# One load of four registers for a batch's columns in a graph kernel

## The edit

Before, each pair's column is read by a load of its own, placed in the queue ahead of the table operation that precedes the pair's addition. Now one call at the head of the batch reads the four neighbouring values into four registers; the additions use one register each. The values, the range given for them and all other operations stay.

```diff
-            def column(p):
-                return dve.value_load(ring_col[0:1, bass.ds(p, 1)], min_val=0, max_val=RING - 1)
+            def columns(g):
+
+                _, at = nc.values_load_multi_w_load_instructions(ring_col[0:1, bass.ds(4 * g, 4)], engines=(mybir.EngineType.DVE,),
+                                                                 min_val=0, max_val=RING - 1)
+                return at
...
-                    at = column(4 * g)
+                    at = columns(g)
                     if more:
                         lanes(g + 1, s)
-                    add(4 * g, 0, at)
-                    at = column(4 * g + 1)
+                    add(4 * g, 0, at[0])
                     if more:
                         tiles(g + 1, s)
                         third(g + 1, s)
-                    add(4 * g + 1, 1, at)
-                    at = column(4 * g + 2)
+                    add(4 * g + 1, 1, at[1])
                     if more:
                         places(g + 1, s, 0)
-                    add(4 * g + 2, 2, at)
-                    at = column(4 * g + 3)
+                    add(4 * g + 2, 2, at[2])
                     if more:
                         places(g + 1, s, 1)
-                    add(4 * g + 3, 3, at)
+                    add(4 * g + 3, 3, at[3])
```

## The computation

```python
x = _layernorm(x + _L0_gnn_ref(x, L0_gnn_weight, L0_gnn_bias, src, dst), axis=-1)
x = _layernorm(x + _L1_gnn_ref(x, edge_index, edge_weight, ...), axis=-1)
x = _layernorm(x + _L2_gnn_ref(x, edge_index, ...), axis=-1)
x = _layernorm(x + _L3_gnn_ref(x, edge_index, edge_attr_96, ...), axis=-1)
# inside: the aggregation of layers 0 to 2
out = jax.ops.segment_sum(msg, dst_a, num_segments=n)
```

## Baseline

| what | value |
|---|---|
| time, median of 3 | 2649.49 us (2645.73 to 2651.6) |
| profiled execution's own time | 2659.13 us |
| its span | 2657.2 us |
| VectorE (DVE) busy, whole span | 1638.0 us, 62% |
| VectorE busy, 60 to 700 us | 576.09 of 640.00 us |
| ScalarE (ACT) busy, 60 to 700 us | 534.30 us |
| TensorE (PE) busy, 60 to 700 us | 504.99 us |
| granted TensorE clock, 60 to 700 us | 0.95 |

### One profiled run, no edit

The page is one execution under the profiler, slowest core; times in us unless marked ns, Lnnn a source line. Parts: engine busy times, 40 slices in busy tenths (PEclk is TensorE's granted clock), DMA queues, the critical chain, the costliest instruction groups (busy, mean ns, idle before and its releaser), DMA issues. The chain is left out here.

```text
span 2657.2 us, 51083 instructions
## 1 busy us (share of the span) xinstructions
PE 2093.9 (79%) x15146; PEld 1790.5 (67%) x15146; DVE 1638.0 (62%) x3530; ACT 808.4 (30%) x2595; POOL 947.2 (36%) x864
## 2 busy tenths in 40 slices
PE   2878787777679999999989667777777777777773
PEld 1545444444358999999868367767777777777772
DVE  8999888889834111144232466766766667667666
ACT  5888788888712000011121300100101000010100
POOL 0122121121100000000000067777777777777771
PEclk9999999999879999999989567777777777767775
DMA  1456565556767888878556176666665665666651
GB/s 49 66 95 98 86 98 86 92 89 95 104 177 283 290 289 290 291 284 298 189 168 216 44 201 174 170 170 172 170 172 167 174 173 165 177 172 173 165 141 37
DMA packets 239453, 435.15 MB, mean 164 GB/s; under 512 B 141721, under 2 KB 157946, under 8 KB 229562
## 3 DMA queue, kind: packets, MB, share of 16 engines
q1 hardware_dynamic: 200503, 353.76, 48.5%
q0 software_dynamic: 38784, 79.48, 11.5%
HBM read 367.31 MB, written 65.83 MB: 163 GB/s over the span
## 5 line engine op out<-in xcount | busy, mean ns | idle before, releaser
L2161 POOL DMA_INDIRECT attention_windowed_vkv<-kv_dram,ttention_windowed_vsrc x808 | 821.2, 1016 | 246.8 <-issue 242.6
L642 ACT ACTIVATE add_edges_hot_lo<-add_edges_hot_lo,add_edges_parts 128x128 bf16<-128x128 bf16 x1616 | 489.3, 387 | 106.1 <-DVE add_edges_hot_lo L750 106.0
L2222 PE MATMUL attention_windowed_vps_s<-attention_windowed_hot,attention_windowed_vmsg 128*104 128x128 f32 x1616 | 319.2, 361 | 249.5 <-DVE attention_windowed_vmsg L2281 248.8
L680 PE MATMUL add_edges_ps_pair<-add_edges_hot,add_edges_hot_lo 128*128 128x300 bf16 x2424 | 458.6, 300 | 0.0
L2222 PEld LDWEIGHTS attention_windowed_vps_s<-attention_windowed_hot,attention_windowed_vmsg 128*104 128x104 f32 x1616 | 270.4, 235 | 276.5 <-DVE attention_windowed_vmsg L2281 243.0
L1173 PE MATMUL graph_layers_acc<-graph_layers_w_tab,graph_layers_g 125*96 125x125 f32 x3750 | 417.7, 270 | 0.0
L1173 PEld LDWEIGHTS graph_layers_acc<-graph_layers_w_tab,graph_layers_g 125*96 125x96 f32 x3750 | 406.6, 163 | 0.0
L674 PE MATMUL add_edges_ps_pair<-add_edges_hot,add_edges_hot_lo 128*128 128x300 bf16 x808 | 245.2, 304 | 160.7 <-DVE add_edges_strip L777 121.5
L2183 ACT ACTIVATE attention_windowed_vmsg<-ttention_windowed_vscore 128x32 f32<-128x32 f32 x202 | 46.3, 229 | 973.4 <-DVE ttention_windowed_vscore L2277 959.3
L777 DVE TENSOR_TENSOR add_edges_strip<-add_edges_strip,add_edges_ps_pair 128x600 f32 x404 | 312.9, 774 | 6.7 <-PE add_edges_ps_pair L680 6.5
L2211 PE MATMUL attention_windowed_vps_e<-attention_windowed_vwe,attention_windowed_vattr 97*128 97x96 f32 x1616 | 300.0, 350 | 21.1 <-DVE attention_windowed_hot L2263 21.1
(11 more groups left out here) (222 smaller groups left out, 2180.2 us busy)
## 6 DMA issues: line engine op xcount, KB each, us to landing
graph_layers_w_tab<-w_blocks SPq DMA_DIRECT2D x75, 1562.5 KB
graph_layers_c_tab<-c_blocks SPq DMA_DIRECT2D x75, 800.0 KB, 4.6
attention_windowed_vdrow<-dstf_dram SPq DMA_DIRECT2D x202, 256.0 KB
w_blocks<-add_edges_strip SPq DMA_DIRECT2D x25, 1562.5 KB, 17.5
attention_windowed_vattr<-in_attr_T SPq DMA_DIRECT2D x202, 192.0 KB
c_blocks<-add_edges_counts SPq DMA_DIRECT2D x25, 800.0 KB, 15.7
attention_windowed_vkv<-kv_dram,ttention_windowed_vsrc POOLq DMA_INDIRECT x808
ttention_windowed_q_rows<-q_dram SPq DMA_DIRECT2D x202, 48.0 KB
```

What stands on the lines that cost most here:

```text
L642: done = nc.scalar.activation(hot_lo[s][:, 1 + part, j, :], hot_lo[s][:, 0, j, :], ACT.Copy, scale=parts[:, part, bass.ds(g * G + j, 1)])
L680: last = nc.tensor.matmul(out[:, 1, 0:PLACES], hot_lo[s][:, 1 + part, e, :], hot[s][:, e, :], start=m == 0 and part == 0, stop=m == 1 and ...
L2161: nc.gpsimd.indirect_dma_start(out=kv[s][:, k, :], out_offset=None, in_=kv_dram, in_offset=bass.IndirectOffsetOnAxis(ap=src4[s][:, k:k + 1 ...
L2222: last = nc.tensor.matmul(ps_s[s % 2][:], msg[s][:, k, :], hot[s][:, k, :], start=k == 0, stop=k == Q4 - 1)
```

## Forecast, written ahead of the run

VectorE's own instruction stream was taken to bound the stage that adds edges into the strip. 0.65 us saved in each of 25 rounds, 16 us, from 2649.5 gave 2633.5 us, 8 times in 10 between 2617 and 2650.

## On the chip

Slower: a run takes 2.2% more time than it did.

The change made the kernel slower: 2706.0 us median of 8 runs (2701.29 to 2710.9) against 2648.99 us (2644.09 to 2655.4), a ratio of 1.0218 with a 95% interval of 1.0203 to 1.0232.

The account below looks back on a forecast made before the run.

Parts of the forecast that it names:

- Where the stage is bound, in VectorE's own instruction stream: Stage adding edges into the strip, 60 to 700 us: VectorE bounds it, waiting mainly for its own instruction stream, 27.0 us before lanes.
- What the removal of three loads a batch saves: Batches behind a round's end, queue empty: 0.65 us of the 0.97 us excess saved in each of 25 rounds, 16 us.
- May grow somewhat because four registers have to be filled: Wait before the lanes comparison, 1.10 us behind a round's end: stays, may grow somewhat with four registers filled instead of one.
- In a dense batch they are hidden: Dense batch, 5.84 us with operations back to back: the register loads and their addresses are hidden there.
- The way to end slower: Wide load and range checks serial before lanes: 1.10 us doubles in 25 rounds, 27 us more, about 2659 us; slower 0.11.

## Looking back

### Why the prediction was wrong

The prediction was 2633.5 us with 0.66 for faster; 2706.0 us was measured, 2.2% slower than before. The loss lies in the first large stage, which adds the edges into the strip in 101 batches, four to a round.

The main cause: the one load brought all four range assertions (that each value lies in the range given for it) into one gap of VectorE's queue, ahead of the lanes comparison, VectorE's first table operation of a batch, where they take about 1.1 us one after another in each of 101 batches. VectorE's idle time there rose from 28.4 to 98.5 us. With the assertions left out the kernel took 2624.01 us, and with the same 404 assertions spread over the four gaps 2628.1 us; both keep the one load of four registers.

- **Where the stage is bound, in VectorE's own instruction stream: right.** In every kernel measured the end of the last addition moved with the idle time of VectorE, to within 8 us, and the rest of the kernel kept its 1932 to 1941 us.
- **What the removal of three loads a batch saves: near in size, its reason not borne out.** The prediction took 16 us, 0.65 us in each of 25 rounds, from the batch behind a round's end, because the queue runs on empty there. Before places and tiles, the other comparisons of a batch, 21.3 us of idle time went to zero; 15.7 us of it had stood in batches behind a round's end and 4.6 us in the third batch of a round. It goes with long loads: 20.3 us of it stood right behind a load of 0.5 us or more. The kernel before has 98 such loads among 404, the changed one has one among 101. One load with the assertions left in their four places gained 22.6 us against the kernel before.
- **"May grow somewhat because four registers have to be filled": the step that failed.** The prediction saw that the wait before the lanes comparison might grow, and put that at nothing in its sum. Filling four registers is not what costs: 343 ns against 307 ns for a single one, at the median. The four assertions do. Behind a round's end the wait went from 1.12 to 1.91 us in the mean of 24 batches, 19.0 us in all; with the assertions left out it was 0.80 us.
- **"In a dense batch they are hidden": true, but for the long loads, of one load in a gap, and wrongly carried over to four assertions in one.** A dense batch is one inside a round. Before, an undisturbed load with its assertion took 0.7 us of the queue in a gap and was hidden, because an addition was running or still to run meanwhile. After, in one dense batch, the head takes about 1.7 us, from 391.06 us to the start of the lanes comparison at 392.78 us; the last addition ended at 392.20 us, so 1.14 us were hidden and 0.58 us showed. With the four single loads of the kernel before all moved to the head and 1.14 us hidden, about 3.0 us of head leave 1.9 us, and 1.85 us was measured. So the 77 batches that the prediction took as free cost more than the 24 behind a round's end: idle time before the lanes comparison rose from 1.4 to 52.5 us in them, 51.1 us of the 70.1 us.
- **The way to end slower: the mechanism was named, and its price was put too low.** The prediction named a serial wide load with range assertions on its four values, doubling 1.10 us in 25 rounds, and put 2659 us on it with 0.11 for slower. The doubling behind a round's end was nearly right (1.12 to 1.91 us). What was missing is again the other 77 batches.

The profile before could have given this: the queue's own records for the load's line list 404 assertions and register operations of 190 ns at the median, beside loads of 307 ns. So it isn't true that such instructions have no rows of their own: asked for the line, the trace lists them. The prediction read only engine rows, where such work shows as "issue", and took load and assertion as one piece that the change divides by four. It divides the loads alone.

### What to carry to other kernels

Here work of the queue that no row of the engine shows (register loads, range assertions) was free as long as it fitted under what was already queued in that gap, 1.14 us in a dense batch of the changed kernel; when such work is merged, ask what stays at one per value and where it now stands. Look at the queue's own records of the line before summing. The best of both was one load of four registers with each assertion kept beside its use (2628.1 us), or no assertions where the range is proven by how the value is made (2624.01 us).

### What the runs showed of the hardware

The length of a register load varied threefold, 297 to 968 ns in the kernel before, along with traffic of the DMA engines. Two stretches of the kernel in which the four single loads of a batch were all moved to its head (2891.08 us), by the records of the queue's loads, first 268.5 to 275.2 us, then 399.6 to 402.5 us:

```profile
L770 DVEq TENSOR_LOAD <-add_edges_ring_col x4: 327/901/920, 270.4 to 273.7; - x4
```

```profile
L770 DVEq TENSOR_LOAD <-add_edges_ring_col x4: 299/300/315, 399.7 to 401.9; - x4
```

and the busy times in those two stretches (us, the engines, TensorE's granted clock, DMA share, GB/s):

```profile
270.30:275.10 4.80, 0.28 (x3) 0.00 (x0) 0.00 (x0) 0.00 (x0) 0.00 (x0) 0.86 0.99 166
399.30:402.60 3.30, 2.52 (x21) 1.51 (x20) 1.45 (x4) 3.17 (x9) 0.08 (x1) 1.00 0.00 0
```

With DMA busy (share 0.99) three of the four loads took about 0.9 us each, with no DMA (0.00) all took 0.30 to 0.32 us; the compute engines were all but idle in the first stretch, so it wasn't they. Counted over the trace of the kernel before, 98 loads took 0.5 us or more, and each of them had DMA packets in flight; of the 150 loads with none in flight all were below 0.4 us. Packets in flight are not enough: 154 of the 254 loads that had some were below 0.4 us too. 68 of the 98 stood in batches behind a round's end, where a block is stored. There the prediction read a batch that took 0.97 us longer than a dense one; the records of that batch's loads, and of the first load of the next, are

```profile
L770 DVEq TENSOR_LOAD <-add_edges_ring_col x5: 311/917/959, 380.3 to 387.1; - x5
```

so that three of them took 0.9 us or more, and fewer loads mean fewer long ones. No run kept the DMA away from the loads, so this is an association and not a shown cause.
